# Quantising pass of an audio transformer: where the next row's projections stand among the score slots

### What does this kernel compute?

```python
qkv = jnp.einsum('bnc,oc->bno', x, fq_weight(w_qkv)) + b_qkv
qkv, _ = fq_act(qkv)                 # one scale for the whole tensor
q, _ = fq_act(qkv[:, :, :C])         # and a second one each for q, k, v
k, _ = fq_act(qkv[:, :, C:2 * C])
v, _ = fq_act(qkv[:, :, 2 * C:])
...
attn = jnp.einsum('bhnd,bhmd->bhnm', q, k) * attn_scale
attn, kv_scale = fq_act(attn)        # needs min and max of all scores
attn = int_softmax(attn, kv_scale)
```

### Which lines change?

TensorE does one head group of the next row in every slot, instead of two in each of three slots. Half of the values follow in slot 3 and half in slot 5. A new semaphore, `q_ps`, says that head groups 0 to 3 are done, and ScalarE reads the head groups in two operations (four, then two), so that `x1_done` now counts two per row. VectorE does the first quantiser behind its reads of slot 1, and the second one behind those of slot 4.

```diff
             def project(r, n):
-                if n < 3:
-                    if n == 0:
-                        pe.wait_ge(xnT_in[r.u], r.k * 16 + 16)
-                        pe.wait_ge(x1_done, r.b + 1)
-                    for m in (2 * n, 2 * n + 1):
-                        project_heads(nc, ps_qk, keep["wqkv"], xnT[:, r.u], m, m)
-                else:
+                if n == 0:
+                    pe.wait_ge(xnT_in[r.u], r.k * 16 + 16)
+                    pe.wait_ge(x1_done, r.b * 2 + 1)
+                if n == 4:
+                    pe.wait_ge(x1_done, r.b * 2 + 2)
+                last = project_heads(nc, ps_qk, keep["wqkv"], xnT[:, r.u], n, n)
+                if n == 3:
+                    last.then_inc(q_ps, 1)
                     pe.wait_ge(v1_done, r.b + 1)
-                    project_values(nc, ps_v, keep["wqkv"], xnT[:, r.u]).then_inc(qkv_ps, 1)
+                if n in (3, 5):
+                    t, w = n // 5, keep["wqkv"]
+                    nc.tensor.matmul(ps_v[0:TR, t, 0:D], xnT[0:DH, r.u, 0, t * TR:t * TR + TR], w[0:DH, 0, QK:QKV],
+                                     start=True, stop=False)
+                    last = nc.tensor.matmul(ps_v[0:TR, t, 0:D], xnT[:, r.u, 1, t * TR:t * TR + TR], w[0:DH + 1, 1, QK:QKV],
+                                            start=False, stop=True)
+                if n == 5:
+                    last.then_inc(qkv_ps, 1)
...
                     if b1 is not None:
                         scores(b1, p)
-                    if a is not None and 1 <= p < 5:
-                        project(a, p - 1)
+                    if a is not None:
+                        project(a, p)
...
                 if a is not None:
+                    act.wait_ge(q_ps, a.b + 1)
+                    nc.scalar.activation(x1[:, 0:4], ps_qk[:, 0:4, 0:S], ACT.Identity, scale=inv1, bias=magic[:])\
+                        .then_inc(x1_done, 1)
                     act.wait_ge(qkv_ps, a.b + 1)
-                    nc.scalar.activation(x1[:], ps_qk[:, :, 0:S], ACT.Identity, scale=inv1, bias=magic[:]).then_inc(x1_done, 1)
+                    nc.scalar.activation(x1[:, 4:6], ps_qk[:, 4:6, 0:S], ACT.Identity, scale=inv1, bias=magic[:])\
+                        .then_inc(x1_done, 1)
...
             def step(a, r, b1):
-                if r is not None:
-                    first_quantiser(r)
                 if b1 is not None:
                     ch.start(b1.b * per_row + ahead)
                 for p in range(PAIRS):
                     if b1 is not None:
                         pair(b1, p)
-                    if r is not None and p == 2:
+                    if r is not None and p == 1:
+                        first_quantiser(r)
+                    if r is not None and p == 4:
                         second_quantiser(r)
```

More of the change, by code:

```diff
@@ L730, in quantise_pass @@
         max_stored = [c.sem(f"max_stored{u}") for u in range(2)]
+        q_ps = c.sem("q_ps")
         qkv_ps = c.sem("qkv_ps")
@@ L809, in _ @@
         def _(act):
-            act.sem_inc(x1_done, 1)
+            act.sem_inc(x1_done, 2)
             act.sem_inc(v1_done, 1)
@@ L847, in first_quantiser @@
             def first_quantiser(r):
-                dve.wait_ge(x1_done, r.b + 2)
+                dve.wait_ge(x1_done, r.b * 2 + 4)
                 nc.vector.tensor_scalar(i1[:], x1[:], par(keep, "top1"), MAGIC, ALU.min, ALU.subtract)
```

### What does the profiler show before the change?

How to read it: one execution, slowest core, us unless ns; L and a number is a source line. 1 busy time by engine, 2 the same in 40 slices (tenths; PEclk the granted TensorE clock), 3 DMA queues, 4 the chain that set the end, 5 groups by cost and what they waited for, 6 DMA issues and landing times. The chain is left out here.

```text
span 4993.9 us, 76866 instructions
## 1 busy us (share of the span) xinstructions
PE 3417.4 (68%) x22355; PEld 2442.5 (49%) x22356; DVE 2662.9 (53%) x5608; ACT 1874.4 (38%) x3711; POOL 673.4 (13%) x665
## 2 busy tenths in 40 slices
PE   3997888858888842999999005999956760019940
PEld 2665555533333321566665005999945650019940
DVE  3666888879999975566665201222236636102222
ACT  0111222229888852455555003555522210005520
POOL 1000000000000000010100262000036500230024
PEclk9998555555555555899999557999967665559975
DMA  3111111111101112112121432111124422221124
GB/s 128 43 46 35 37 35 37 35 28 31 32 27 32 32 43 83 56 65 73 65 73 57 120 86 61 50 50 50 51 84 129 124 89 87 40 66 50 51 87 133
DMA packets 337229, 312.43 MB, mean 63 GB/s; under 512 B 149052, under 2 KB 306219, under 8 KB 335616
## 3 DMA queue, kind: packets, MB, share of 16 engines
q1 hardware_dynamic: 294400, 255.08, 17.3%
q0 software_dynamic: 36864, 37.31, 2.8%
q10 hardware_dynamic: 5888, 19.12, 1.0%
HBM read 165.84 MB, written 144.77 MB: 62 GB/s over the span
## 5 line engine op out<-in xcount | busy, mean ns | idle before, releaser
L2301 DVE COPY experts_w1s<-weights_w 128x1158 f32 x202 | 154.5, 765 | 617.6 <-ACT experts_gT L2271 417.8
L2234 PE MATMUL experts_ps_o<-weights_w,experts_gT 128*128 x2424 | 447.6, 335 | 0.0
L2271 ACT ACTIVATE experts_gT<-experts_ps_h,experts_w1s 128x128 f32<-128x128 f32 x1212 | 334.3, 375 | 286.7 <-PE experts_ps_h L2225 286.7
L2264 ACT ACTIVATE experts_xT<-experts_ps_x,weights_gb 128x128 f32<-128x128 f32 x404 | 163.0, 454 | 743.0 <-PE experts_ps_x L2211 743.0
L2234 PEld LDWEIGHTS experts_ps_o<-weights_w,experts_gT 128*128 128x128 f32 x2424 | 388.3, 190 | 24.4
L2210 PE MATMUL experts_ps_x<-kept_ident,experts_x 128*128 128x128 f32 x202 | 56.1, 277 | 492.7 <-DMA experts_x<-slotted 490.6
L2306 DVE TENSOR_TENSOR experts_out<-experts_ps_o,weights_b 128x192 f32<-128x192 f32 x202 | 72.2, 358 | 547.8 <-PE experts_ps_o L2234 547.8
L1890 DVE TENSOR_REDUCE fattn_top<-fattn_ps_s 125x4 f32<-125x1000 f32 x192 | 230.3, 1199 | 195.9 <-PE fattn_ps_s L1617 195.6
L2221 PE MATMUL experts_ps_h<-experts_xT,experts_w1s 128*128 128x128 f32 x2424 | 306.3, 276 | 0.0
L2221 PEld LDWEIGHTS experts_ps_h<-experts_xT,experts_w1s 128*128 128x128 f32 x2424 | 289.3, 193 | 0.0
L2285 POOL DMA_INDIRECT slotted<-experts_rows_x,experts_slots x192 | 228.6, 1190 | 410.1 <-DMA experts_slots<-slots 296.0
(11 more groups left out here) (393 smaller groups left out, 7394.2 us busy)
## 6 DMA issues: line engine op xcount, KB each, us to landing
experts_x<-slotted SPq DMA_DIRECT2D x202, 96.0 KB, 1.9
slot_out<-experts_out SPq DMA_DIRECT2D x202, 96.0 KB, 1.6
slotted<-tok_zeros ACTq DMA_DIRECT2D x12, 1056.0 KB, 15.1
qk<-quant_qk SPq DMA_DIRECT2D x32, 375.0 KB
isoft_qk<-qk SPq DMA_DIRECT2D x32, 375.0 KB
hxl<-fattn_ax SPq DMA_DIRECT2D x32, 375.0 KB
fattn_cx<-hxl SPq DMA_DIRECT2D x32, 375.0 KB
weights_w<-in_w SPq DMA_DIRECT2D x16, 579.0 KB, 12.2
```

Source lines behind the costliest of these rows:

```text
L2234: last = nc.tensor.matmul(ps_o[:, r.u, 0:D], gT[:, r.u, i, :], w2[:, bass.ds(e, 1), i, :].squeeze(1), start=(i == 0), stop=(i == HC - 1))
L2271: last = nc.scalar.activation(gT[:, r.u, i, :], ps_h[:, r.u, i % 2, at:at + SLOTS], ACT.Gelu, bias=w1s[:, r.u, W1_BIAS + i:W1_BIAS + i + 1])
```

### What were the times without the change?

| what | value |
|---|---|
| time, median of 3 runs | 5010.52 us (5010.02 to 5010.67) |
| profiled execution, its time | 4995.77 us |
| profiled execution, its span | 4993.9 us |
| mean granted TensorE clock over the span | 0.725 of full speed |
| first reads of scores in this pass (192 instructions) | start from 472.9 to 1080.5 us |
| busy share of the span | PE 68%, DVE 53%, ACT 38%, POOL 13% |

### Faster or slower?

New time over old: 0.9889, so faster.

| | before | changed |
|---|---|---|
| time, median | 5010.6 us (5010.02 to 5011.32, 4 runs) | 4955.72 us (4946.89 to 4960.79, 4 runs) |
| ratio, 95% interval | | 0.9889 (0.9871 to 0.9906) |
| profiled execution: time, span | 4995.77 us, 4993.9 us | 4955.56 us, 4953.7 us |
| this pass, first projection to last row end | 632.9 us | 583.8 us |
| one row in the steady stretch | 19.33 and 19.53 in turn, mean 19.43 us | 18.00 us |

A forecast was written before the change was run, and what follows sets the result against it. TensorE was taken to bound the row: 17.13 us without its wait, plus switching, about 18.0 instead of 19.53. Some 30 rows at 1.5 us take 45 us off 5010.5, about 4966 us, 4948 to 4986 us 8 times in 10.

The forecast's parts named there:

- Who sets the row afterwards: In this pass's steady rows, TensorE sets the row at about 18.0 us: four slots of 2.57 and two of 3.87.
- The price of two more visits: TensorE without its wait needs 17.13 us a row; six visits to the projections instead of four add switching, giving 18.0 us.
- The size of the gain: Some 30 steady rows gain 1.5 us each, 45 us off 5010.5; the first rows and the ends gain less.
- ScalarE off the path: ScalarE, busy 4.67 us a row, stays off the path, and so does its extra operation.
- VectorE's waits hidden: VectorE needs 17.1 us a row without waits; two score buffers let TensorE's longer slots 3 and 5 hide those remaining.
- The ways to the other side: Later TensorE stretch at the lower clock, or quantised row late for next scores: 5030 us; over 0.2% slower, chance 0.04.

### Why was the prediction right?

The main cause of the gain: in the old order TensorE did the next row's projections in lumps (two head groups in each of slots 1 to 3, the values in slot 4, nothing in slots 5 and 0), so that VectorE ran dry behind the lumps and TensorE, with only two score buffers, stood 2.40 us a row behind the two slots that had none. Spread evenly, TensorE never stops, and the row (the time from one batch row to the next in the steady stretch) falls from 19.43 to 18.00 us. With the quantisers left in their old places, the spread projections and the read of the accumulators in two parts alone give a row of 18.00 us and 0.9899 of the time; with only the quantisers moved the row is 19.39 us. The spread needs the two-part read beside it: with one read, and the quantisers late, the row is 19.15 us.

- **Who sets the row afterwards.** The prediction said TensorE, at about 18.0 us, from 0.61 us for a score block, 1.96 us for one head group and 1.3 us for half of the values. Measured were 0.61, 1.96, 1.29 and 18.00 us. Taking half of the minimum away from VectorE (16.81 down to 13.60 us busy in the row) left the row at 18.00 us.
- **The price of two more visits.** The prediction took what TensorE needed before as 19.53 - 2.40 = 17.13 us. That row holds a second wait, in front of the scores of slot 2:

```profile
1017.77 0.68 PE L795 MATMUL quant_ps_s<-quant_qk 32*125 32x250 bf16 x4 [0.20 <-DVE quant_least L870]
```

So TensorE needed 16.93 us, in line with the 16.94 us that it was busy. After the change it needs 18.00: the spread costs 1.07 us a row in changing between scores and projections, where the prediction's terms made it 0.9, and still wins, since the waits it removes (2.40 and 2.60 us in turn) were longer. The Trainium skill, page "TensorE: Matmul & The Clock Gate", section "Wait — 56ns, not 53.3ns?", has back-to-back matmuls start N ÷ 1.2 GHz apart while the array is cold, which would make an estimate of 208 ns for 250 columns. This trace does not agree for these f32 matmuls: two of them take 0.83 us (903.70 to 904.53 in the changed kernel), 415 ns each, twice the estimate, and the measurement decides.
- **The size of the gain.** The prediction had 30 rows at 1.5 us, 45 us, with less from the first and last rows, and 4966 us. The pass gave 49.1 us. Two terms were off. The row period was taken from one window of 19.53 us, but rows of 19.33 and 19.53 us alternate (the 0.20 us wait comes in every other row), so a row gained 1.43 us, and the 29 periods, two faster ones at the start of the changed pass among them, 43.3 us. And the start of the pass was put down as a place that gains less than a steady row; it gained 5.9 us. There the first quantiser stood ahead of the first row's scores and waited for the second row's projections, which stood behind ScalarE's single read and then ran in part at the lower clock (pairs of matmuls came 0.84 us apart instead of 0.42, about 1.6 us in all by my estimate). With the two-part read alone the first scores were read 18.1 us after the first matmul, with the late quantisers alone 20.1, with all parts of the change 16.7, and 22.8 before. The forecast of 4966 us lay 10 us above the measured 4955.7: 4 us of that are the pass, and the other 6 came from outside it, where no run ties them to the change, so how near the total came is in part luck.
- **ScalarE off the path.** The prediction said so from its 4.67 us of work a row, and its extra operation did indeed cost nothing. But it missed what splitting ScalarE's read in two is for. With the projections spread and the accumulators read in one operation, TensorE waits 1.08 us a row for ScalarE, an engine idle for three quarters of the row, and the row is 19.15 us, the pass 624.0 us instead of 583.8. A share of busy time does not tell whether an engine's one read holds up the next write of the same buffer.
- **VectorE's waits hidden.** The prediction expected VectorE's remaining waits to vanish behind TensorE's two longer slots. They are not hidden but harmless: one of at most 1.0 us a row remains behind slot 3's longer projections, and TensorE does not wait because of it.
- **The ways to the other side** did not come. The prediction feared that the quantised row would come late for the next row's scores; written behind slot 4, it was in time, and TensorE did not wait for it. It also feared a later stage at the lower clock, and an end at 5030 us. The second attention pass did spend more time at the lower clock in the changed kernel's profiled execution, but it lost 5 us by it, and the kernel with the spread and half of the minimum lost none there (last section), so the change is not shown to cause it.

The parts do not add up, they need each other: late quantisers alone shorten the pass by 3.6 us, the two-part read alone by 3.6 us, the spread with late quantisers but one read by 9.0 us, the spread with the two-part read by 47.8 us, and all three by 49.1 us. A spread with one read and the old quantisers, which would be the spread by itself, was not tried.

### What carries over to other kernels?

When two engines are each busy 85% of a loop and both wait, put their orders of work side by side: uneven slots on one, even ones on the other and few buffers between them make both wait, and evening out the slots can win even at the cost of more switches. Removing a slot without work also removes the place where another engine's read was hidden, so look at what that read releases and split it at the same time. Take a loop's period over several turns before multiplying it.

### What did the runs show of the hardware?

- TensorE without a pause in the records does not by itself have the higher clock. From 500 to 1000 us it was busy 100 us in every 100 in the changed kernel, and the granted clock was 0.50 (1.2 GHz) throughout, as with 87 us busy before. At the start of the same pass, where TensorE did projections alone from 449.75 us on, the granted clock rose from 0.50 and was 1.00 from 458 to 476 us. It was back at 0.50 from 478 us, after TensorE had begun to wait for VectorE between scores (busy 5.2 of the 8 us from 470 to 478), and it did not rise again although TensorE was busy 20.00 of the 20 us behind that. The Trainium skill, page "TensorE: Matmul & The Clock Gate", section "What's actually happening", says that activity releases the throttle. The first microseconds of the pass agree (0.50, then 1.00); from 480 us on, taken by the busy share of the profile, the trace does not. What kept the clock low there was not tested.
- The clock goes with the spread of the times behind the pass. In the second attention pass it went up and down before it stayed at 1.00. In the first 50 us from its first score matmul the granted clock was 0.83 with only the quantisers moved and 0.82 in the changed kernel with half of the minimum, and the pass, first to last score matmul, took 706.4 and 706.3 us. It was 0.78 in the kernel before (708.7 us), and 0.64 in the changed kernel, 0.61 with the quantisers back in their places and 0.65 with one read (713.4, 713.4 and 713.3 us). The timed runs show the same: of 19 of the kernel before, the one with a mean granted clock of 0.729 was the fastest (4979.07 us), and the three with 0.723 took 4998.73 to 5006.35 us. Why the clock falls differently in each execution is not shown.
- The kernel before itself was not as steady as its first runs suggest: 5010.02 to 5011.32 us in four runs, 4979.07 to 5006.35 us in 19 others. Within each profiled execution the steady rows, in contrast, repeated to 0.02 us (before, each of the two lengths), and the readings above rest on them.
